# Products that end in PSUM, and a second bank for the second LN2 tile, in the feed-forward stage of an adaLN block

## The edit

The two up sums are written back into the PSUM banks they come from (banks of products 3 and 6) instead of into the SBUF tiles `up_1` and `up_0`, which are gone; the multiplications that follow read them there. `READ_BY` of these two banks is moved to the multiplications. The second LN2 tile of units 5 and 6 is transposed into bank 7 instead of bank 6, and the waits of TensorE around it follow: each transposition waits for the down sum that was in its bank, and the next unit's products in banks 6 and 7 wait for the copy-out of the tile in their bank.

```diff
--- before.py
+++ after.py
@@ -81,7 +81,7 @@
 B11, B21, T2, T1, B22, T3, T4 = range(7)
 PRODUCTS = ((W11, B11), (W12, B21), (S2, T2), (S1, T1), (S4, B22), (S3, T3), (W22, T4))
 USED_BY = {x: k for k, (_, x) in enumerate(PRODUCTS)}
-READ_BY = (None, 1, 2, 6, 4, 5, 7)
+READ_BY = (None, 1, 2, 9, 4, 5, 8)
 NSUM = 9
 LOW_POOL, LOW_DVE = (B11, T2, T1, B22), (B21, T3, T4)
 X_SUM = {T1: 1, T2: 2, T3: 3, T4: 4}
@@ -235,8 +235,6 @@
         hid_lo = [[sb(f"hid_lo{v}_{k}", NM * TC, F32R, ((24, 56)[v] + 4 * k) * KB) for k in range(2)] for v in range(2)]
         hidden = [sb(f"hidden{k}", NM * TC, F32, (32 + 4 * k) * KB) for k in range(2)]
         base_sum = sb("base_sum", TC, F32, 40 * KB)
-        up_1 = sb("up_1", TC, F32, 44 * KB)
-        up_0 = sb("up_0", TC, F32, 46 * KB)
 
 
         qk_scr = nc.dram_tensor("qk_scr", (B, 2, DH, 4, H // 2, S), F32, kind="Internal").ap()
@@ -370,6 +368,11 @@
 
         def ps_bank(t):
             return bank[t][:, :] if t < 4 else wide[t // 2 - 2][:, (t % 2) * TC:(t % 2 + 1) * TC]
+
+        def ln2_bank(n):
+            if n < NI:
+                return bank[n % 2]
+            return ps_bank(7 if (n - NI) in (5, 7) else 6)
 
         def product_bank(m, k):
             return k if m == 0 else (k + 7) % 8
@@ -789,7 +792,7 @@
             def transpose_xn2(n):
                 pe.wait_ge(xn_done, NT + n + 1)
                 after(pe, h2_done, n - 1)
-                ps = bank[n % 2] if n < NI else ps_bank(6)
+                ps = ln2_bank(n)
                 for f in range(NF):
                     inst = nc.tensor.transpose(ps[:, f * P:(f + 1) * P], xn2_of(n)[:, f * P:(f + 1) * P], ident[:, :])
                 inst.then_inc(xn2_t, 1)
@@ -822,8 +825,8 @@
                         pe.wait_ge(h2_done, NI - 1 + t)
                     elif t in OUT_BANK:
                         pe.wait_ge(res_done, NT - len(OUT_BANK) + OUT_BANK.index(t) + 1)
-                elif t == 6 and u - 1 in LN2_IN:
-                    pe.wait_ge(h2_done, NI + LN2_IN[u - 1][-1] + 1)
+                elif t >= 6 and len(LN2_IN.get(u - 1, ())) > t - 6:
+                    pe.wait_ge(h2_done, NI + LN2_IN[u - 1][t - 6] + 1)
                 elif t == 6 and u == 1:
                     released(0, 6)
                 elif u == 1:
@@ -876,10 +879,7 @@
                     down(u - 1, 0, False)
                     down(u - 1, 1, False)
                 for i in LN2_IN.get(u, ()):
-                    if i == LN2_IN[u][0]:
-                        pe.wait_ge(res_done, NT + (u - 1) * NI + 1)
-                    else:
-                        pe.wait_ge(h2_done, NI + i)
+                    pe.wait_ge(res_done, NT + (u - 1) * NI + 1 + LN2_IN[u].index(i))
                     transpose_xn2(NI + i)
             for k in range(2):
                 down(NU - 1, k, True)
@@ -1454,14 +1454,15 @@
                 dve.wait_ge(products, 7 * q + 6)
                 nc.vector.tensor_tensor(base_sum[:, :], ps[5], base_sum[:, :], ALU.add).then_inc(sums, 1)
                 dve.wait_ge(sums, n + 5)
-                nc.vector.tensor_tensor(up_1[:, :], ps[3], base_sum[:, :], ALU.add).then_inc(sums, 1)
+                nc.vector.tensor_tensor(ps[3], ps[3], base_sum[:, :], ALU.add).then_inc(sums, 1)
                 dve.wait_ge(products, 7 * q + 7)
-                nc.vector.tensor_tensor(up_0[:, :], ps[6], base_sum[:, :], ALU.add).then_inc(sums, 1)
+                nc.vector.tensor_tensor(ps[6], ps[6], base_sum[:, :], ALU.add).then_inc(sums, 1)
                 dve.wait_ge(sums, n + 7)
                 dve.wait_ge(silu_0, q + 1)
-                nc.vector.tensor_tensor(hidden[0][:, seg], hidden[0][:, seg], up_0[:, :], ALU.mult).then_inc(sums, 1)
+                nc.vector.tensor_tensor(hidden[0][:, seg], ps[6], hidden[0][:, seg], ALU.mult).then_inc(sums, 1)
                 dve.wait_ge(silu_1, q + 1)
-                nc.vector.tensor_tensor(hidden[1][:, seg], hidden[1][:, seg], up_1[:, :], ALU.mult).then_inc(sums, 1)
+                dve.wait_ge(sums, n + 6)
+                nc.vector.tensor_tensor(hidden[1][:, seg], ps[3], hidden[1][:, seg], ALU.mult).then_inc(sums, 1)
 
             def accumulate(u, k, t):
                 n = u // NJ * NI + k * TPC + t
```

## The computation

```python
mod = (silu(c) @ wmod).reshape(2, 6, 1, 512)
sa, ca, ga, sb, cb, gb = (mod[:, k] for k in range(6))
ga, gb = sign(ga) * max(|ga|, 0.25), sign(gb) * max(|gb|, 0.25)
h = layernorm(x) * (1 + ca) + sa
x = x + ga * causal_attention_with_rope(h, wq, wk, wv, wo)
h = layernorm(x) * (1 + cb) + sb                # "LN2"
x = x + gb * ((silu(h @ w_gate.T) * (h @ w_up.T)) @ w_down.T)
```

## The kernel as it stood

| quantity | value |
|---|---|
| time, median of 3 runs | 1076.76 us (1073.31 to 1076.91) |
| profiled execution: own time, span in the profile | 1077.8 us, 1075.7 us |
| TensorE (PE) busy | 1015.1 us, 94% |
| VectorE (DVE) busy | 793.3 us, 74% |
| GpSimd (POOL) busy | 519.2 us, 48% |
| ScalarE (ACT) busy | 473.7 us, 44% |

### Profiler output for the unedited kernel

One profiled execution on the slowest core, in us unless ns is written; L12 is line 12 of the kernel. 1 busy time (PEld: TensorE's weight loads), 2 busy tenths in 40 slices (PEclk: granted clock), 3 DMA queues, 4 the chain that ended last, 5 costly groups with the idle time before them and its releaser, 6 DMA issues. The chain is left out here.

```text
span 1075.7 us, 13783 instructions
## 1 busy us (share of the span) xinstructions
PE 1015.1 (94%) x4785; PEld 739.0 (69%) x4785; DVE 793.3 (74%) x1543; ACT 473.7 (44%) x849; POOL 519.2 (48%) x381
## 2 busy tenths in 40 slices
PE   5999998999999999999999999996795999999998
PEld 3778786555545555545777788885684888888887
DVE  4856675776777676742897888986689889888875
ACT  5533423455555556554644444443442333233331
POOL 1334433224323335222376676564647766666672
PEclk9999999899999999999999999998898999999999
DMA  9363546555636546424211111111101131111102
GB/s 349 118 210 113 163 150 189 126 119 115 129 92 127 129 106 143 94 84 143 62 40 59 59 40 28 51 59 59 46 13 59 40 105 53 59 59 59 59 20 78
DMA packets 37029, 102.36 MB, mean 95 GB/s; under 512 B 8656, under 2 KB 9440, under 8 KB 30944
## 3 DMA queue, kind: packets, MB, share of 16 engines
q1 hardware_dynamic: 31280, 73.69, 21.6%
q10 hardware_dynamic: 5680, 27.79, 11.5%
HBM read 75.76 MB, written 21.11 MB: 90 GB/s over the span
## 5 line engine op out<-in xcount | busy, mean ns | idle before, releaser
L991 ACT ACTIVATE probs<-wide 128x512 f32<-128x512 f32 x288 | 152.7, 601 | 127.1 <-PE wide L644 119.3
L847 PE MATMUL bank<-x_op,w_op 128*128 128x512 f32 x768 | 188.0, 400 | 15.1 <-DVE x_res L1470 13.1
L847 PEld LDWEIGHTS bank<-x_op,w_op 128*128 128x128 f32 x768 | 147.0, 193 | 49.6 <-issue 12.0
L667 PE MATMUL bank<-probs,v_all 128*33 128x512 f32 (+3 forms) x768 | 139.4, 495 | 0.0
L847 PE MATMUL wide<-x_op,w_op 128*128 128x512 f32 x576 | 136.0, 389 | 1.0 <-DVE x_res L1365 0.6
L1571 POOL TENSOR_SCALAR_AFFINE_SELECT probs<-probs 128x512 f32<-128x512 f32 (+1 forms) x80 | 44.0, 550 | 188.2 <-ACT probs L991 188.2
L847 PEld LDWEIGHTS wide<-x_op,w_op 128*128 128x128 f32 x576 | 108.0, 188 | 24.4 <-issue 2.1
L1639 POOL TENSOR_TENSOR w_op<-gu_st,w_op 128x512 fp32r<-128x512 f32 x64 | 76.3, 1213 | 92.5 <-ACT w_op L1065 92.5
L644 PE MATMUL wide<-qk 98*128 98x512 f32 (+3 forms) x384 | 116.4, 365 | 1.2 <-ACT probs L991 0.9
L1264 DVE CUSTOM_DVE_ANT_0 bank<-bank,mask 128x128 f32<-128x128 f32 (+3 forms) x160 | 78.5, 501 | 45.2 <-PE bank L621 43.1
L1639 POOL TENSOR_TENSOR w_op<-w_sum,w_op 128x1024 fp32r<-128x1024 f32 x32 | 83.4, 2605 | 23.9 <-ACT w_op L1071 23.9
(11 more groups left out here) (169 smaller groups left out, 1954.4 us busy)
## 6 DMA issues: line engine op xcount, KB each, us to landing
qk<-qk_scr ACTq DMA_DIRECT2D x45, 512.0 KB, 8.1
gu_st<-wffn_dram SPq DMA_DIRECT2D x16, 1024.0 KB, 5.1
qk_scr<-roped_hi SPq DMA_DIRECT2D x32, 256.0 KB
qk_scr<-roped_lo SPq DMA_DIRECT2D x32, 256.0 KB
dn_st<-wffn_dram SPq DMA_DIRECT2D x16, 512.0 KB, 3.6
x_t<-x_dram SPq DMA_DIRECT2D x16, 256.0 KB, 6.6
wmod_sb<-wmod_b_dram SPq DMA_DIRECT2D x2, 2048.0 KB, 10.9
o_cols<-x_cols SPq DMA_DIRECT2D x64, 64.0 KB, 2.2
```

The costliest lines, as they stand in the source:

```text
L667: inst = nc.tensor.matmul(bank[half][64 * u:64 * u + DH + 1, q:q + width], v_all[:, v0:v0 + DH + 1], probs[slot % NPB][:, u * TC + c:u * T ...
L847: inst = nc.tensor.matmul(ps_bank(product_bank(m, k)), w_cols(m, wp, w, 1)[:, f * P:(f + 1) * P], x_op[x][:, (2 * xp + f) * TC:(2 * xp + f ...
L991: nc.scalar.activation(probs[slot % NPB][:, u * TC:(u + 1) * TC], exp_bank[n % NW], ACT.Exp).then_inc(exp_done, 1)
```

## Timing with the edit

The edit saved 1.5% of the run time.

The changed kernel takes 1059.72 us, the median of four runs (1057.47 to 1063.51), against 1076.84 us for the kernel before, timed beside it. The ratio is 0.9851 with a 95% interval of 0.9813 to 0.9889: about 17 us less by the medians. The profiled execution is the run of 1063.51 us, the longest of the four, with a span of 1061.5 us. Its busy times, beside those of before: TensorE 1014.3 us (1015.1), VectorE 778.7 us (793.3), GpSimd 508.9 us (519.2), ScalarE 473.3 us (473.7). TensorE does the same work and waits less.

A forecast was written before the change was run, and what follows sets the result against it. The prediction took TensorE to set the feed-forward stage. Waits of 13.6 us plus restarts of 2 × 2 us made 17.6 us off 1076.76 us, with VectorE's effects counted as zero: 1059 us, range 1053 to 1067 us.

The forecast's parts named there:

- The waits for h go: LN2 tiles of units 5 and 6: second transposition stops waiting for ScalarE's copies, 13.6 us; slow restarts go, about 2 us each.
- That this is worth 17.6 us: Feed-forward stage: 13.6 us of waits plus two restarts of 2 us come off the kernel's 1076.76 us in full.
- That no new wait need replace it: After unit 6's LN2 tiles: next group needs bank 6 at about 776.9 us; ScalarE had emptied it by 774.35 us.
- That TensorE runs without gaps apart from units 5 and 6 and the change of batch: Feed-forward stage: TensorE sets it; from 640 us on it waits 13.6 us for ScalarE, 10.7 us for VectorE's x_res additions.
- VectorE's saved time counted as zero: Feed-forward multiplications: 0.68 us rather than 1.04 us each, beside TensorE's path nearly everywhere; batch-change gain and possible cost counted zero.
- The longer hold of bank 3 as the danger: Feed-forward stage: TensorE stops about 2.1 us in each of 16 units, 33 us, making 1092 us; slower by over 0.5%: 0.03.

## Afterwards

### Why the prediction came out right in sum and wrong in its parts

The main cause of the 17 us: TensorE waits less for the other engines in units 1 to 8 of the feed-forward stage (30.4 us of waits before, 16.6 us in the changed kernel), and both halves of the change do it. With the second bank for the second LN2 tile alone the kernel took 1068.13 us, with the up sums in PSUM alone 1070.91 us, against 1075.43 us for the kernel before in the same runs; with both it took 1059.72 us. In the profiled runs the feed-forward stage was 8.7 us, 5.7 us and, with both, 15.3 us shorter. The medians differ by 17.1 us, the whole profiled runs by 14.3 us. The attention stage, which the change doesn't touch, ended at times up to 5.2 us apart in the profiled runs, so for these the difference of the stages is the cleaner number.

*The waits for h go.* Right. The prediction said that the second transposition of units 5 and 6 would no longer stand behind ScalarE's copy of the first, 13.6 us in all, and that the slow restart behind it would go, about 2 us each time. In the trace of the changed kernel both are gone: the eight transpositions run together, and the 24 matmuls behind them take 5.70 us instead of 7.79 us in unit 6. Behind unit 5's tiles they had taken 6.91 us, so the restarts were 1.3 and 2.2 us over the 5.60 us of the full clock, 3.5 us in all and not 4.

*That this is worth 17.6 us.* Wrong; this is the step that failed. With this part alone the stage got 8.7 us shorter (on top of the sums in PSUM it was worth 9.7 us). VectorE stood close behind ScalarE: with the second bank alone TensorE waits 1.42 and 3.07 us at the two transposition places until VectorE's additions free bank 6, and behind the second of these waits the 24 matmuls still take 6.94 us. At the change of batch its waits for VectorE grow from 11.1 to 13.5 us, so that the stretch from unit 7's first matmul to unit 9 takes 82.56 us instead of 79.93 us. Taking a wait away gives only the time until the next engine is ready.

*That no new wait need replace it.* Half right. The prediction reckoned that the next products would find their banks empty. Ahead of unit 6 that held. From unit 6's first matmul to unit 7's the changed kernel saves only 4.1 us, where the prediction counted 8.5 us (6.54 us of wait and 2 us of restart behind unit 5's tiles). Its timeline there:

```profile
740.15 1.20 DVE L1382 TENSOR_TENSOR w_sum<-gu_st 128x256 f32<-128x256 f32 x1
741.26 1.51 DVE L1383 TENSOR_TENSOR w_sum<-gu_st 128x256 f32<-128x256 f32 x1
...
745.64 0.29 ACT L897 ACTIVATE std<-mv,eps_sb 128x1 f32<-128x1 f32 x1 [0.69 <-DVE mv L1164]
745.84 0.58 ACT L1092 ACTIVATE base_sum<-wide 128x512 f32<-128x512 f32 x1
...
751.96 0.68 DVE L1465 TENSOR_TENSOR hidden<-bank,hidden 128x512 f32<-128x512 f32 x1
...
752.79 1.16 PE L869 MATMUL bank<-w_dn,hid_hi 128*128 128x512 f32 x4 [1.94 <-DVE hidden L1465]
...
754.38 1.91 PE L869 MATMUL bank<-w_dn,hid_hi 128*128 128x512 f32 x4
```

ScalarE copies the first sum of the group only after the statistics of two LN2 tiles, which wait for VectorE; ahead of them VectorE has the two `w_sum` additions of the first rows, which took 0.42 us each in the kernel before. The last of VectorE's nine operations then ends at 752.64 us, and TensorE, which no longer waits earlier, waits here for the bank. Of the matmuls behind this wait four take 1.91 us, where four take 1.07 us at the full clock. The view by windows of the same kernel (the granted clock is the number behind the five engines, as a share of 2.4 GHz) shows the full clock ahead of it and 1.2 GHz at these four:

```profile
720.00:740.00 20.00, 20.00 (x94) 16.58 (x93) 15.70 (x22) 10.46 (x18) 13.93 (x8) 1.00 0.25 79
754.40:756.00 1.60, 1.60 (x5) 1.30 (x4) 1.60 (x2) 0.00 (x0) 1.60 (x2) 0.50 0.00 0
```

Behind unit 6's tiles the restart was saved, 2.1 us, but the stretch from there to unit 9 got no shorter, 79.99 us instead of 79.93 us: the waits grew by 0.5 us at the change of batch and by 0.36 us ahead of it, and the first 24 matmuls of the new batch took 10.0 us instead of 9.0 us. The prediction had put the effect on the change of batch at nothing.

*That TensorE runs without gaps apart from units 5 and 6 and the change of batch.* Not quite. The list that this rested on begins at 640 us. From 560 to 640 us TensorE waited another 4.3 us, and 2.7 us in the changed kernel, where the one wait left is a new one, for the bank of product 3.

*VectorE's saved time counted as zero.* Wrong. The prediction said that it lies beside TensorE's path nearly everywhere. It does from unit 9 on, where nothing changed; in the units with LN2 tiles VectorE's lateness was what TensorE waited for next. The cleanest measure is the pair with equal banks and equal releases, where only the place of the up sums differs: with the sums in SBUF the stage was 8.3 us shorter than before (1067.19 us for the kernel), with the sums in PSUM 15.3 us (1059.72 us). The place of the operands alone is worth 7.0 us in the stage, the shorter LN2 normalisations that came with it included. Its mechanism is a contest with GpSimd: with both factors in SBUF one line of multiplications took 691 to 1681 ns, every stretched one beside an instruction of GpSimd, and with one factor in PSUM 690 to 693 ns, though half of all multiplications still ran beside GpSimd. The Trainium skill says the same in "SBUF — State Buffer", section "Who interferes with whom": a VectorE instruction with two SBUF inputs contends with a GpSimd instruction that reads SBUF, and one with at most one SBUF input, outside what the section calls the 2-port perf modes, doesn't. The trace agrees for the multiplications, by the numbers just given.

*The longer hold of bank 3 as the danger.* The prediction named it as the strongest way to a slower kernel, three operations of VectorE in each unit, 33 us. With the second bank and the later release, but the sums still in SBUF, TensorE waited 11.2 us for the multiplications, yet the stage was as long as without the later release (489.91 and 489.46 us): unit 6 got 2.2 us longer, and the stretch with the change of batch 2.2 us shorter, because TensorE then waited less for `x_res`. So beside sums in SBUF the hold cost half a microsecond in the profiled runs, and nothing in the medians (1067.19 us with it, 1068.13 us without).

That the time came out at the predicted 1059 us is therefore luck: one term was counted twice too large, and the other, counted as zero, made up for it. Both halves taken by themselves, 1068.13 and 1070.91 us, lie outside the predicted range of 1053 to 1067 us.

### What to carry to other kernels

When a wait is removed, look for the engine that would have ended it next, and count only the time up to there: here 13.6 us of waits and 3.5 us of slow matmuls behind them bought 8.7 us. An engine with slack over the whole span can still be late in the few units that carry extra work, and shortening it there pays. Where VectorE and GpSimd share a stretch, look at the shortest and longest duration of a VectorE line: a wide spread means that moving one operand to PSUM may give back the difference.

### What was not expected of the hardware

The LN2 normalisation (`TENSOR_SCALAR` on SBUF) shortened too, although the change doesn't touch it. All eight in the feed-forward stage took 2.43 us on average before, 19.5 us in all, and 8.1 us in the changed kernel. The timeline of the changed kernel in unit 5 shows both kinds side by side:

```profile
719.07 0.55 DVE L1171 TENSOR_SCALAR xn<-x_res,mv,rstd 128x512 f32<-128x512 f32 x1
...
719.23 2.65 POOL L1640 TENSOR_TENSOR w_op<-w_sum,w_op 128x1024 fp32r<-128x1024 f32 x1
...
719.72 2.44 DVE L1171 TENSOR_SCALAR xn<-x_res,mv,rstd 128x512 f32<-128x512 f32 x1
```

The first begins ahead of GpSimd's subtraction and takes 0.55 us; the second begins inside it and ends 0.28 us after it. With the up sums in PSUM, six of the eight begin 0.12 to 0.18 us ahead of such a subtraction and take 0.55 us; before, all eight began inside an instruction of GpSimd. The normalisation has only one 128x512 input in SBUF and is stretched all the same; no run here shows why. The contest was in part only moved: VectorE's four `w_sum` additions, whose inputs stay in SBUF, took 119.9 us from 560 us on in the changed kernel and 101.2 us before.
